# Mamba pairs: the decays' exponents brought by transfers and formed on ScalarE in place of TensorE broadcasts

## The chip, the cores and the metric

The kernel runs as one program on one core of a Trainium2 chip. The metric is the device time of one execution in microseconds (us); lower is better. Engines are named as in the profile: PE is TensorE (PEld its weight loads), DVE is VectorE, ACT is ScalarE, POOL is GpSimd, SP is SyncE, which only issues DMAs here.

## The reference, cut to what matters

Two layers run over four sequences of 512 tokens with 256 channels, all in float32. The first is causal attention with 16 heads beside a small linear layer. The second is a Mamba-2 block with 64 heads of 64 channels beside a gated feed-forward layer (FFN). The Mamba block is what the change touches:

```python
dA = dt_c * A ; cum = jnp.cumsum(dA, axis=2)              # within a chunk of time
diff = cum[:, :, :, None, :] - cum[:, :, None, :, :]      # cum_i - cum_j, never positive where i >= j
decay = jnp.exp(jnp.where(mask, diff, -inf))
scores = einsum(C_c, B_c) * decay * dt_c
Y_diag = einsum(scores, x_c)                              # inside the chunk
states = einsum(decay_states * dt_c, B_c, x_c)
new = chunk_decay * prev + st                             # state carried from chunk to chunk
Y_off = einsum(C_c, prev_states, exp(cum))                # from earlier chunks
hidden = (Y_diag + Y_off + D * x) * silu(gate)
```

The kernel does this algebra with chunks of 128 tokens, four to a sequence (`NT = 4`, `W = 512`).

## The kernel before

The four sequences run one after the other; sequence 0 is written out because it also splits every weight into a high and a low part and stores them, sequences 1 and 2 are one loop, and sequence 3 is written out. In each sequence come 16 attention heads, the attention output, a start of the Mamba block with the FFN (`mamba_start`), and then 32 pairs of Mamba heads (`NPAIR = 32`). Pairs run in a software pipeline written out by hand: each engine has its own `pair(n, ...)`, and order on an engine is the order of the code. Waits are on counted semaphores. A few counters begin above zero ("credits"), so that a buffer's first use doesn't wait.

PE's pair n does, in this order: `turn_x(n)` (four transposes), `project_x(n+1)` and `project_gate(n+1)` (six matmuls of 512 columns each), `off_block(n-1)` (C times the carried states), `spread_cum(n+1)`, `project_out(n-2)`, `mask_cum(n+1)`, `make_states(n)` and `in_block(n)`. `spread_cum` copies one head's row of `cum` to all 128 partitions by a matmul with a picking column (`pick`); `mask_cum` adds -1e10 above the diagonal, once ACT's `decays` has read the unmasked rows. In `decays` ACT takes exp of `cum` for the rows `grow` that scale the off-block result; in `mixes` it takes exp of the masked rows with `-cum_j` as bias, in eight instructions of 128 columns.

DVE's pair n does `base(n-1)` (D times x plus the in-block result), x times dt (line 1496), two products with `cb` (line 1484), convolution taps 1 and 2 of pair n+1 (line 1337), `off(n-1)` (line 1467: off-block result times `grow`), tap 3, `total_y` (line 1472), `gated` (line 1478), `conv_end` (line 1346) and `pair_gate` (line 1332). The taps begin when ACT's `tap_now` (line 1101, called by `pair_conv_start`) has read the result of `project_x`, and `conv_end` waits for ACT's `conv_tanh` (line 1106). POOL's pair n does `weigh_x` (line 531), `add_squares` (line 566), `carry_states` (lines 543 and 548) and `hid_low` (line 559), and in sequence 0 also `split_low` (line 523). SP brings the weights of pair n+2 and the output weights of pair n.

## Time and profile before

| | |
|---|---|
| Runs | 2166.64, 2167.99, 2168.57 us; median 2167.99 |
| Profiled execution | 2167.26 us, of which the span shown by the profile is 2165.5 us |
| TensorE clock granted | 0.988 of full speed, as a mean |
| Busy | PE 2007.6 us (93%), DVE 1610.2 (74%), ACT 1274.9 (59%), POOL 785.5 (36%) |
| DMA | 180.20 MB, mean 83 GB/s |

A busy share here is a mean over stages with different limits. The figures for PE are time in which some matmul was in flight, not time at its peak. Where two numbers stand in a row of the timeline, they are the start and the time taken, in us from the start of the span; a row with x2 or more merges neighbouring instructions of one line.

### The profile page before, as it was taken

To read this page: it belongs to the slowest core of one execution; us is meant where nothing else is said; L and a number is where in the kernel's file an instruction comes from. 1 tells how busy PE (TensorE), PEld (TensorE's weight loads), DVE (VectorE), ACT (ScalarE), POOL (GpSimd) and SP (SyncE) were. 2 spreads that over 40 slices of the span, in tenths; PEclk is the share of its full clock that TensorE was granted. 3 is DMA by queue.
4 is the path that set the end of the run, shared out by engine and by line. 5 is a ranking of instruction groups with operands and counts; after the bars stand their busy time and mean duration, and the time that the engine had idled before them with its cause. 6 is when DMAs were issued, how large, how long until landed. Compare 5 with 4: busy or idle time off the path is not lost.

```text
span 2165.5 us, 43621 instructions
## 1 busy us (share of the span) xinstructions
PE 2007.6 (93%) x12940; PEld 1652.1 (76%) x12940; DVE 1610.2 (74%) x2956; ACT 1274.9 (59%) x3110; POOL 785.5 (36%) x1128
## 2 busy tenths in 40 slices
PE   5999989999899998999989999999999999999997
PEld 4888577777688857777778885777778887677776
DVE  4774589999677458888867745888887773588886
ACT  3562388888555227777745513777774552477775
POOL 2210157777300014556530001556661000155565
PEclk9999999999999999999999999999999999999999
DMA  5330233333322002323322200232232220133321
GB/s 188 116 124 1 83 103 131 131 131 126 112 78 75 32 25 74 94 90 87 92 75 87 77 30 17 88 95 87 87 97 83 83 72 1 40 89 94 94 87 54
DMA packets 100366, 180.20 MB, mean 83 GB/s; under 512 B 8337, under 2 KB 30033, under 8 KB 100177
## 3 DMA queue, kind: packets, MB, share of 16 engines
q1 hardware_dynamic: 100304, 179.40, 26.3%
q8 instruction: 37, 0.61, 0.1%
q14 instruction: 25, 0.20, 0.0%
HBM read 139.52 MB, written 39.85 MB: 83 GB/s over the span
## 4 chain that ended last, share of the span: by engine, by line
PE 47%; issue 27%; ACT 11%; DVE 11%; POOL 2%; ACTq 1%; DVEq 1%; DMA 0%; POOLq 0%
PE bank L650 21%; DVE conv_acc L1337 5%; PE bank L893 4%; ACT conv_acc L1101 4%; PE bank L770 4%; ACT place L1183 4%; PE bank L868 3%; PE bank L876 3%; DVE y_in L1467 3%; PE bank L859 3%; PE bank L750 3%; PE bank L778 2%; ACT bank L1190 1%; PE bank L792 1%; DVE place L1472 1%
## 5 line engine op out<-in xcount | busy, mean ns | idle before, releaser
L650 PE MATMUL bank<-xn_r,w_r 128*128 128x512 f32 x2304 | 587.9, 404 | 18.9 <-issue 9.2
L650 PEld LDWEIGHTS bank<-xn_r,w_r 128*128 128x128 f32 x2304 | 421.9, 191 | 113.8 <-issue 24.7
L1337 DVE SCALAR_TENSOR_TENSOR conv_acc<-bank,conv_sb,conv_acc 128x511 f32<-128x511 f32 (+2 forms) x408 | 304.4, 746 | 97.9 <-ACT conv_acc L1101 80.2
L1190 ACT ACTIVATE bank<-bank,cum_neg 128x128 f32<-128x128 f32 x1024 | 288.1, 361 | 47.3 <-PE bank L859 44.2
L1031 ACT ACTIVATE place_r<-bank 128x512 fp32r<-128x512 f32 (+1 forms) x384 | 199.2, 563 | 177.7 <-PE bank L650 151.5
L1269 DVE TENSOR_TENSOR place_r<-bank,place_r 128x512 fp32r<-128x512 f32 (+1 forms) x384 | 231.0, 641 | 87.7 <-ACT place_r L1031 86.7
L650 PE MATMUL bank<-place_r 128*128 128x512 f32 (+3 forms) x1536 | 284.6, 333 | 5.3 <-DVE place_r L1269 4.5
L650 PEld LDWEIGHTS bank<-place_r 128*128 128x128 f32 x1536 | 236.9, 191 | 23.0 <-DVE place_r L1269 9.5
L543 POOL TENSOR_TENSOR carry<-state,dec 128x128 f32<-128x128 f32 x256 | 105.2, 411 | 407.1 <-ACT state L1026 385.6
L517 POOL TENSOR_TENSOR rstd<-var_eps,minus_half 128x4 f32<-128x4 f32 (+2 forms) x12 | 9.7, 807 | 665.9 <-DVE var_eps L1282 665.9
L1055 ACT ACTIVATE place<-bank,bias 128x512 f32<-128x512 f32 (+3 forms) x256 | 131.4, 526 | 161.0 <-DVE bias L1317 161.0
L1183 ACT ACTIVATE place<-bank 64x384 f32<-64x384 f32 x256 | 124.1, 485 | 164.4 <-DVE y_in L1467 162.9
L650 PEld LDWEIGHTS bank<-wo_r,place_r 128*128 128x128 f32 x1536 | 198.7, 188 | 16.9 <-POOL place_r L559 4.5
L650 PE MATMUL bank<-wo_r,place_r 128*128 128x256 f32 x1536 | 203.9, 282 | 6.0 <-POOL place_r L559 4.5
L559 POOL TENSOR_TENSOR place_r<-place,place_r 128x512 fp32r<-128x512 f32 x128 | 165.8, 1295 | 7.8 <-ACT place_r L1084 7.8
L566 POOL TENSOR_TENSOR sumsq<-sumsq,place 128x512 f32<-128x512 f32 x128 | 165.2, 1291 | 0.0
L1484 DVE TENSOR_TENSOR shared<-bank,cb 128x512 f32<-128x512 f32 x256 | 163.7, 681 | 0.0
L1101 ACT ACTIVATE conv_acc<-bank,conv_sb 128x512 f32<-128x512 f32 x136 | 106.0, 779 | 70.2 <-PE bank L650 60.3
L859 PE MATMUL bank<-ident_bf,causal_bf 128*128 128x512 bf16 x256 | 77.5, 384 | 70.4 <-ACT place L1183 70.1
L893 PE MATMUL bank<-shared,place 128*64 128x128 f32 x2048 | 140.1, 279 | 0.0
L1461 DVE SCALAR_TENSOR_TENSOR place<-place,d_sb,bank 128x512 f32<-128x512 f32 x128 | 95.4, 746 | 48.0 <-PE bank L893 48.0
L548 POOL TENSOR_TENSOR state<-state,carry 128x128 f32<-128x128 f32 x256 | 121.4, 474 | 20.1
(142 smaller groups left out, 3544.6 us busy)
## 6 DMA issues: line engine op xcount, KB each, us to landing
w_r<-pair_split SPq DMA_DIRECT2D x96, 512.0 KB, 4.3
w_r<-qkv_split SPq DMA_DIRECT2D x48, 512.0 KB, 4.0
wo_r<-out_split SPq DMA_DIRECT2D x96, 256.0 KB, 2.6
pair_split<-w_r SPq DMA_DIRECT2D x32, 512.0 KB, 3.3
qkv_split<-w_r SPq DMA_DIRECT2D x16, 768.0 KB, 3.8
w_r<-qkv_split SPq DMA_DIRECT2D x48, 256.0 KB, 3.1
raw<-in_w_pair SPq DMA_DIRECT2D x32, 256.0 KB, 3.5
out_split<-wo_r SPq DMA_DIRECT2D x32, 256.0 KB, 2.0
```

The lines of the kernel that those rows point to most:

```text
L559: pool.tensor_tensor(hid_r[:, par, 1, :], hid, hid_r[:, par, 0, :].bitcast(F32), ALU.subtract).then_inc(s_hid_split, 1)
L566: pool.tensor_tensor(sumsq[:], sumsq[:], square, ALU.add).then_inc(s_summed, 1)
L650: ins = mm(out, lhsT=w(a), rhs=m(b), start=(start and i == 0), stop=(stop and i == 2), **kw)
L859: mm(bank[3 + h][:].rearrange("p (t i) -> p t i", t=NT), lhsT=causal_bf[:], rhs=ident_bf[:].unsqueeze(1).to_broadcast([P, NT, P]), start=F ...
L893: ins = mm(bank[5][h * HD:(h + 1) * HD, c * P:(c + 1) * P], lhsT=x_dt[:, par, c, h * HD:(h + 1) * HD], rhs=mix[:, par, h, c * P:(c + 1) * ...
L1031: A(dst, src, ACT.Copy).then_inc(done, 1)
L1101: A(conv_acc[:], src, ACT.Identity, bias=conv_sb[:, ch, TAPS:TAPS + 1], scale=conv_sb[:, ch, TAPS - 1:TAPS]).then_inc(s_tap0, 1)
L1183: ins = A(grow[h * HD:(h + 1) * HD, par, 0:W - P], bank[3 + h][h * HD:(h + 1) * HD, P:W], ACT.Exp)
L1190: ins = A(bank[3 + h][:, c * P:(c + 1) * P], bank[3 + h][:, c * P:(c + 1) * P], ACT.Exp, bias=cum_neg[:, c, bass.ds(n * 2 + h, 1)])
L1269: tt(dst, src, high.bitcast(F32), ALU.subtract).then_inc(done, 1)
L1337: stt(out=conv_acc[:, back:W], in0=src[:, 0:W - back], scalar=conv_sb[:, ch, TAPS - 1 - back:TAPS - back], in1=conv_acc[:, back:W], op0=AL ...
L1484: return tt(mix[:, par, h, :], bank[3 + h][:], cb[:].rearrange("p t i -> p (t i)"), ALU.mult)
```

## The change

Rows of `cum` no longer go through PE. DVE writes the negated rows (`neg_cum`), SP stores them once per sequence to DRAM (`cum_save`), and for each pair SP loads the two heads' rows back, repeated over all 128 partitions (`spread_load`, 512 KB, into `spread`, which lies where the attention values lay). Eight ACT instructions form `relu(cum_j - cum_i)` for both heads (`spans`), one ACT instruction takes exp of minus that for both heads (`mixes`, 1024 columns into two neighbouring banks, `both`), and one forms exp(cum) (`growth`, 768 columns). The triangle's mask is now multiplied into `cb` once per sequence, and `pick`, `cum_r`, `spread_cum`, `mask_cum` and `decays` are gone.

The off-block result is now formed with C already scaled: POOL multiplies `c_grow` by C (`weigh_c`, 768 columns), and PE's `off_block` adds straight onto the in-block result in bank 5, in six matmuls of 64 output rows. So DVE's `off` and `total_y` are gone. The carrying of states moves from POOL (four instructions of 128 columns) to DVE (four of 64 columns, as the last step of its pair). The order on each engine changes with it:

```diff
 PE   pair(n):
     turn_x(b, n, par)
+    off_block(b, n - 1, 1 - par)
     project_x(b, n + 1, 1 - par)
     project_gate(b, n + 1, 1 - par)
-    off_block(b, n - 1, 1 - par)
-    spread_cum(b, n + 1, 1 - par)
+    make_states(b, n, par)
     project_out(b, n - 2, par, ...)
-    mask_cum(b, n + 1)
-    make_states(b, n, par)
     in_block(b, n, par)

 off_block:
-    pe.wait_ge(s_carried, (N + 1) * 4)
+    pe.wait_ge(s_carried, N * 2 + 4)
+    pe.wait_ge(s_c_grow, N + 1)
     for c in range(1, NT):
-        ins = mm(bank[2][:, (c - 1) * P:c * P], lhsT=state[:, c - 1, :], rhs=c_t[:, c * P:(c + 1) * P], start=True, stop=True)
+        for h in range(2):
+            ins = mm(bank[5][h * HD:(h + 1) * HD, c * P:(c + 1) * P], lhsT=state[:, c - 1, h * HD:(h + 1) * HD],
+                     rhs=c_grow[:, par, h, (c - 1) * P:c * P], start=False, stop=True, skip_group_check=True)

 SP:
+    def cum_save(b):
+        sp.wait_ge(s_cum_ev, b + 1)
+        sp.dma_start(cum_rows[bass.ds(b, 1), :, :].rearrange("b h w -> h (b w)"), neg_cum[0:MH, :]).then_inc(s_cum_saved, 16)
+        sp.wait_ge(s_cum_saved, b * 16 + 16)
+    def spread_load(b, n, par):
+        sp.wait_ge(s_mix_exp, b * NPAIR + n + 1)
+        sp.dma_start(spread[:, par, :], cum_rows[bass.ds(b, 1), bass.ds(n * 2, 2), :].rearrange("b h w -> b (h w)")
+                     .to_broadcast([P, 2 * W])).then_inc(spread_in[par], 16)
     pair_fetch(i * 2 + par + 2, par)
+    spread_load(b, i * 2 + par + 2, par)
     out_fetch(b, i * 2 + par, par)

 POOL pair(n):
     weigh_x(b, n, par)
     split_low(...)                       # sequence 0 only
-    add_squares(b, n - 2); carry_states(b, n)
+    weigh_c(b, n, par)
     hid_low(b, n - 1, 1 - par)
+    add_squares(b, n - 1)
+    def weigh_c(b, n, par):
+        pool.wait_ge(s_grow_ev, b * NPAIR + n + 1)
+        pool.tensor_tensor(c_grow[:, par, :, :], c_grow[:, par, :, :],
+                           c_t[:, P:W].unsqueeze(1).to_broadcast([P, 2, W - P]), ALU.mult).then_inc(s_c_grow, 1)

 ACT:
+    def spans(n, par):
+        act.wait_ge(spread_in[par], (N - par + 2) * 8)
+        act.wait_ge(s_mix_exp, N + 1)
+        for h in range(2):
+            for c in range(NT):
+                ins = A(span[par][:, h, c * P:(c + 1) * P], spread[:, par, h * W + c * P:h * W + (c + 1) * P], ACT.Relu,
+                        bias=cum_t[:, c, bass.ds(n * 2 + h, 1)])
+        ins.then_inc(s_span, 1)
+    def growth(n, par):
+        A(c_grow[:, par, :, :], spread[:, par, :].rearrange("p (h w) -> p h w", h=2)[:, :, P:W], ACT.Exp,
+          scale=-1.0).then_inc(s_grow_ev, 1)
+    def mixes(n, par):
+        act.wait_ge(s_span, N + 1)
+        act.wait_ge(s_mix_ready, N + 1)
+        A(both[:], span[par].rearrange("p h w -> p (h w)"), ACT.Exp, scale=-1.0).then_inc(s_mix_exp, 1)
 ACT  pair(n):
+    spans(n + 1, 1 - par)
+    act.wait_ge(s_off_done, N + 1)
+    growth(n + 1, 1 - par)
     pair_conv_start(b, n + 1)
     w_high(...)                          # sequence 0 only
+    hid_high(b, n - 1, 1 - par)
     gate_tanh(b, n + 1, 1 - par)
-    decays(n + 1); conv_tanh(K + n + 3); mixes(n + 1, 1 - par, 0)
-    copy_out(state[:].rearrange("p c q -> p (c q)"), bank[2][:, 0:W - P], s_state_ev)
-    mixes(n + 1, 1 - par, 1); hid_high(b, n - 1, 1 - par); squares(b, n - 1)
+    copy_out(state[:, 0, :], bank[2][:, 0:P], s_state_ev)
+    squares(b, n - 1)
+    conv_tanh(K + n + 3)
+    mixes(n + 1, 1 - par)
     out_high(n, par)                     # sequence 0 only

 DVE:
+    def mixed(par):
+        return tt(mix[:, par, :, :], both[:].rearrange("p (h w) -> p h w", h=2),
+                  cb[:].rearrange("p t i -> p (t i)").unsqueeze(1).to_broadcast([P, 2, W]), ALU.mult)
+    def carry_states(n):
+        dve.wait_ge(s_state_ev, N + 2)
+        for c in range(1, NT - 1):
+            if c > 1:
+                dve.wait_ge(s_carried, N * 2 + c + 1)
+            for h in range(2):
+                half = slice(h * HD, (h + 1) * HD)
+                ins = stt(out=state[:, c, half], in0=state[:, c - 1, half],
+                          scalar=dec[:, NT - 2 + c, bass.ds(n * 2 + h, 1)],
+                          in1=bank[2][:, c * P + h * HD:c * P + (h + 1) * HD], op0=ALU.mult, op1=ALU.add)
+            ins.then_inc(s_carried, 1)
 DVE  pair(n):
-    base(n - 1)
     x times dt
-    mixed(par, 0); mixed(par, 1); tap 1; tap 2; off(n - 1); tap 3; total_y(n - 1); gated(n - 1)
-    conv_end(n + 1); pair_gate(n + 1)
+    mixed(par); base(n - 1); gated(n - 1); tap 1; tap 2; tap 3
+    pair_gate(n + 1); conv_end(n + 1); carry_states(n)
     out_low(n - 1)                       # sequence 0 only
```

In `mamba_start` PE's first `spread_cum` and `mask_cum`, ACT's copy `cum_r` and DVE's low part of it are gone; ACT's `spans(0)` stands there, and `growth(0)` and `mixes(0)` wait for the FFN's output.

## Rows read from the trace of the kernel before

**Rows 1.** The page: the chain that ended last, by engine.

```profile
PE 47%; issue 27%; ACT 11%; DVE 11%; POOL 2%; ACTq 1%; DVEq 1%; DMA 0%; POOLq 0%
```

**Rows 2.** Line 1461 (`base`, once a pair) in sequences 0 and 3.

```profile
L1461 DVE SCALAR_TENSOR_TENSOR place<-place,d_sb,bank x32: 733/742/748, 280.8 to 570.9; 128x512 f32<-128x512 f32 x32
...
L1461 DVE SCALAR_TENSOR_TENSOR place<-place,d_sb,bank x32: 746/748/749, 1880.8 to 2148.8; 128x512 f32<-128x512 f32 x32
```

**Rows 3.** The chain from 1500 to 1518 us: start, time, what.

```profile
1499.73 0.56 DVE y_in L1467
...
1508.47 0.56 DVE y_in L1467
```

**Rows 4.** The timeline of one steady pair of sequence 2.

```profile
1503.99 3.02 PE L650 MATMUL bank<-xn_r,w_r 128*128 128x512 f32 x12
...
1505.95 0.78 ACT L1101 ACTIVATE conv_acc<-bank,conv_sb 128x512 f32<-128x512 f32 x1 [0.39 <-PE bank L650]
...
1506.85 0.83 PE L883 MATMUL bank<-c_t,state 128*128 128x128 f32 x6
1506.91 1.64 DVE L1337 SCALAR_TENSOR_TENSOR conv_acc<-bank,conv_sb,conv_acc 128x511 f32<-128x511 f32 x2 [0.56 <-ACT conv_acc L1101]
...
1507.43 0.70 PE L851 MATMUL bank<-cum_r,pick 128*128 128x512 f32 x2
...
1507.97 1.58 PE L650 MATMUL bank<-wo_r,place_r 128*128 128x256 f32 x12
...
1510.06 0.63 ACT L1106 ACTIVATE conv_th<-conv_acc 128x512 f32<-128x512 f32 x1
...
1510.09 0.60 PE L859 MATMUL bank<-ident_bf,causal_bf 128*128 128x512 bf16 x2 [0.54 <-ACT place L1183]
1510.18 0.69 DVE L1478 TENSOR_TENSOR place<-place 128x512 f32<-128x512 f32 x1
...
1510.53 0.83 PE L876 MATMUL bank<-shared,b_sb 128*128 128x128 f32 x6
1510.72 1.11 ACT L1190 ACTIVATE bank<-bank,cum_neg 128x128 f32<-128x128 f32 x4
1510.79 0.68 DVE L1346 SCALAR_TENSOR_TENSOR place<-conv_th,conv_acc 128x512 f32<-128x512 f32 x1
1511.29 1.09 PE L893 MATMUL bank<-shared,place 128*64 128x128 f32 x16
...
1512.32 0.66 PE L868 MATMUL bank<-ident,place 128*128 128x128 f32 x4
```

**Rows 5.** Groups by line and shape, whole span: busy us, mean ns, idle before.

```profile
L1190 ACT ACTIVATE bank<-bank,cum_neg 128x128 f32<-128x128 f32 x1024 | 288.1, 361 | 47.3 <-PE bank L859 44.2
...
L1484 DVE TENSOR_TENSOR shared<-bank,cb 128x512 f32<-128x512 f32 x256 | 163.7, 681 | 0.0
...
L1467 DVE TENSOR_TENSOR y_in<-bank,place 128x384 f32<-128x384 f32 x128 | 70.2, 549 | 18.2 <-PE bank L883 18.2
...
L523 POOL TENSOR_TENSOR w_r<-raw,w_r 128x768 fp32r<-128x768 f32 x16 | 29.3, 1833 | 122.4 <-ACT w_r L1047 122.4
...
L1069 ACT ACTIVATE xn_r<-xn_t 128x1024 fp32r<-128x1024 f32 x8 | 8.4, 1051 | 0.2
...
L1411 DVE SCALAR_TENSOR_TENSOR dt_tmp<-dt_raw 128x256 f32<-128x256 f32 x4 | 1.7, 424 | 0.1
```

**Rows 6.** The timeline in sequence 0: POOL beside DVE's `total_y`.

```profile
401.19 0.83 POOL L531 TENSOR_TENSOR shared<-place,dec 128x384 f32<-128x384 f32 x1
...
403.38 1.27 POOL L566 TENSOR_TENSOR sumsq<-sumsq,place 128x512 f32<-128x512 f32 x1
...
403.72 1.35 DVE L1472 TENSOR_TENSOR place<-place,y_in 128x384 f32<-128x384 f32 x1
```

**Rows 7.** DMA issues: KB each, median us from issue to landing.

```profile
w_r<-pair_split SPq DMA_DIRECT2D x96, 512.0 KB, 4.3
```

More of the change, by code:

```diff
@@ L131, in two_layers @@
         hid, y, square = (place[:, i * W:(i + 1) * W] for i in (6, 9, 10))
-        grow = place[:, 7 * W:9 * W].rearrange("p (a w) -> p a w", a=2)
+        span_b = sb("span_b", [P, 2 * W])
+        span = [t.rearrange("p (h w) -> p h w", h=2) for t in (place[:, 7 * W:9 * W], span_b[:])]
         place_r = sb("place_r", [P, 8 * W + 2 * NP], F32R)
@@ L430, in first_sequence @@
                     pair_load(n, n)
+                cum_save(0)
+                for n in range(2):
+                    spread_load(0, n, n)
                 for n in range(2):
@@ L466, in sequence @@
                     x_load(b + 1)
+                cum_save(b)
+                for n in range(2):
+                    spread_load(b, n, n)
                 with sp.Fori(0, NPAIR // 2 - 1) as i:
@@ L600, in sequence, with pair @@
                     normalised(b + 1)
-                def pair(n, par, ahead, before=2):
+                def pair(n, par, ahead, more=True, begin=False):
                     weigh_x(b, n, par)
-                    if ahead:
-                        pick_heads(b, n + 2, par)
-                        if first(b):
-                            split_low(NH + n + 2, par, 2 * D)
-                    elif not last and par == 0:
+                    if ahead and first(b):
+                        split_low(NH + n + 2, par, 2 * D)
+                    elif not ahead and not last and par == 0:
                         xn_low(b * 2 + 2)
-                    if before > 1:
-                        add_squares(b, n - 2)
-                    carry_states(b, n)
-                    if before > 0:
+                    weigh_c(b, n, par)
+                    if not begin:
                         hid_low(b, n - 1, 1 - par)
+                        add_squares(b, n - 1)
                 pool.wait_ge(s_dec_ready, b + 1)
-                pair(0, 0, True, before=0)
-                pair(1, 1, True, before=1)
+                pair(0, 0, True, begin=True)
+                pair(1, 1, True)
                 with pool.Fori(1, NPAIR // 2 - 1) as i:
@@ L622, in sequence @@
                 pair(NPAIR - 2, 0, False)
-                pair(NPAIR - 1, 1, False)
-                add_squares(b, NPAIR - 2)
+                pair(NPAIR - 1, 1, False, more=False)
                 hid_low(b, NPAIR - 1, 1)
@@ L1490, in pair @@
                     ch = n + 1 if isinstance(n, int) else bass.ds(n + 1, 1)
-                    if not begin:
-                        base, off, total_y, gated = tail(n - 1, 1 - par)
-                        dve.wait_ge(s_hid_ready, N)
-                        base()
                     dve.wait_ge(s_x_turned, N + 1)
@@ L1498, in pair @@
                        dt_sb[:, :, bass.ds(n * 2, 2)].unsqueeze(3).to_broadcast([P, NT, 2, HD]), ALU.mult).then_inc(s_xdt_ready, 1)
[L1499 to L1513 removed]
+                    dve.wait_ge(s_mix_exp, N + 3)
+                    mixed(par).then_inc(s_mix_ready, 1)
+                    if not begin:
+                        base, gated = tail(n - 1, 1 - par)
+                        dve.wait_ge(s_hid_ready, N)
+                        base()
                         gated()
                     if more:
[L1516 removed]
+                        conv_taps(K + n + 3, ch, bank[1])
                         if not begin:
@@ L1519, in pair @@
                         pair_gate(b, n + 1, 1 - par)
+                        conv_end(K + n + 3, xs[:, 1 - par, :])
+                    elif not last:
+                        qk_low(b + 1, 0)
+                    carry_states(n)
                     if not begin and first(b):
```

166 lines of the change are left out of this document (45 added, 121 removed).

## The prediction

> **What bounds the kernel now.** I read the page first: the chain that ended last goes 47% through PE, 11% each through ACT and DVE, and 27% is "issue", so no single engine bounds the kernel; the work hands on between engines [rows 1]. Then the line that runs once a pair. Its first and last starts give (570.9 - 280.8)/31 = 9.36 us a pair in sequence 0 and (2148.8 - 1880.8)/31 = 8.65 in sequence 3 [rows 2]; between neighbouring steps of the chain at 1500 us lie 8.74 us [rows 3]. So the 128 pairs hold some 1,110 us, half of the span, and a tenth of a us in each is 13 us. Last the timeline of one pair [rows 4]. The chain there is off-block result, DVE's `off`, ACT's `decays`, PE's mask, states, in-block, `turn_x`, `project_x`, ACT's `tap_now`, two taps, `off` again. The reader is to see that PE waits 0.54 us before the mask, and that `tap_now` begins only 1.96 us after the projections start (1505.95 - 1503.99), since it needs the first of the two.
>
> **PE.** Gone per pair: `spread_cum` 0.54 (1507.43 to 1507.97), the mask 0.44 (1510.09 to 1510.53) and the wait of 0.54 before it. `off_block` took 0.58 (1506.85 to 1507.43). It now has six matmuls of the shape of `in_block`, whose eight take 1.03 (1511.29 to 1512.32), so 0.77 [rows 4]. PE could do a pair in 8.74 - 0.54 - 0.54 - 0.44 + 0.19 = 7.41 us. That gain is only room: PE now stands still until `conv_end` lets `turn_x` go, and again until DVE, last in its pair, has carried the states, because `off_block` was moved ahead of the projections.
>
> **DVE.** Gone: `off` and `total_y`, 0.55 each [rows 5]. `mixed` as one product of 1024 columns: from 0.681 at 512 and 0.549 at 384 columns, 1.03 ns a column, so 1.21 in place of two at 0.64 apart, 0.07 less. Added: four carries of 64 columns. From 0.75 for a tap and 1.02 ns a column (0.684 at 512 against 0.424 at 256) each takes 0.29 [rows 4, 5]. Independent ones follow 0.2 apart; the second chunk waits for the first, and such a wait between two taps costs 0.14 (1.64 for two of 0.75). So 1.02 from the first to the next free slot and 1.10 to the last result. Bounds: 0.8 if the waits hide, 4 x (0.29 + 0.14) = 1.7 if nothing overlaps. I take 1.02 and 1.10, by the taps. DVE's own work is then some 7.9 us a pair.
>
> **ACT.** Gone: `decays`, eight exps and two thirds of the state copy. Added: eight `spans` of the shape of line 1190, which took 1.11 for four of 0.361, so 0.25 apart [rows 4, 5]: 2.0 us. They read SBUF, which this row does not; unoverlapped at 0.36 they are 2.9, and a still dearer price is the fourth rival. `growth` (768 columns) lies between 0.63 for 512 and 1.05 for 1024: 0.84; `mixes` is 1.05. ACT's own loop is `conv_tanh` 0.63, `mixes` 1.05, `spans` 2.0, `growth` 0.84, `tap_now` 0.78, a hand-over of 0.18 (1506.91 less the end of `tap_now`, 1506.73), three taps 2.53 and 0.05 back: 8.06 us, or 9.0 with the dear spans. It hides behind the loops below until a span costs more than 0.35. The Trainium skill, "ScalarE: Activation LUTs", section "Rules for kernel authors", speaks against this placement: relu and adds belong on VectorE. Its section "What ACT_TABLE_LOAD costs" gives an ACTIVATE with a pointer bias as 280 ns plus 0.833 ns a column, with 93 ns of overlap, so by estimate 0.294 apart; ACT's loop would be 8.4 us by that, and the sum the same.
>
> **POOL.** Gone: the four carries. Added: `weigh_c`, 768 columns, 1.83 by the row of that size [rows 5]. It follows `weigh_x`, 0.83 [rows 6]. `hid_low` and `add_squares` stay.
>
> **Where POOL meets DVE.** In sequence 0 `total_y` took 1.35 us where it takes 0.549 elsewhere; POOL's `add_squares` ran from 403.38 to 404.65, and `total_y`, started at 403.72, ended at 405.07, 0.42 after POOL let go [rows 5, 6]. Both inputs of `total_y` lie in SBUF. `mixed`, with one input in PSUM, keeps its mean of 0.681 over all 256 [rows 5]. Now `gated` (both inputs in SBUF, 0.69 [rows 4]) comes right behind `mixed` and `base`, and that is just when POOL is in `weigh_c`. The Trainium skill has this as a rule ("SBUF — State Buffer", section "SBUF: two separate sides"): VectorE with two SBUF inputs and GpSimd share a port pair, and the loser blocks for the whole instruction. By that rule, the trace agrees.
>
> **The steady pair after, two loops.** By way of POOL, from the start of x times dt: 0.68, hand-over 0.18, `weigh_x` 0.83, `weigh_c` 1.83, rest of `gated` 0.56 (0.42 + 128 columns), less 0.07 overlap, taps 2.53, `conv_tanh` 0.63 with an estimated 0.04 on each side, `conv_end` 0.61 (1510.18 to 1510.79 for its neighbour), carries 1.02: 8.88 us. By way of PE, from the last carry: 0.05, `off_block` 0.77, then 1.96 to `tap_now`, 0.78, 0.18, taps 2.53, 0.71, 0.61, carries 1.10: 8.69 us. Against 8.74 the first is 0.14 longer. Hidden behind them: the transfer. `spread_load` can go when `mixes(n)` is done and is needed when `mixes(n+1)` is done, a pair later; a load of the same 512 KB lands in 4.3 [rows 7], and even behind a weight load of the same size it has 1 to 2 us to spare.
>
> **Sequence 0.** `split_low` now stands between `weigh_x` and `weigh_c` and waits for ACT, so `gated` meets no POOL work, but `conv_end` and `out_low` do, by 0.1 to 0.4. I take the PE loop, 8.69, plus 0.3: 9.0 against 9.36.
>
> **The sum.** Sequences 1 to 3: 90 pairs x 0.14 = +12 us. Sequence 0: 31 x (9.0 - 9.36) = -11. Ends of the four sequences: DVE's last steps lose 0.55 + 0.55 ahead of the last `hid`, partly waited for elsewhere, and at the start the first `spans` and `growth` stand before `tap_now` where ACT was idle; together -3 (between -6 and +2). Net -2 on a span of 2165.5, hence 2163.5; with the 1.8 us around the span 2165.3, and the median of the runs lies 0.7 above the profiled execution: 2166 us. A difference below 0.2% (4 us) can't be told from no change with this kernel.
>
> **Rivals.**
> First, no lock (faster). POOL's product may be cheaper or earlier, or `gated` may slip in between; then the PE loop rules, with carries at 0.8 it is 8.39, and sequence 0 gives its 11: 90 x -0.35 - 11 - 3 = -45, so 2123 us; with carries at 1.1 it is 90 x -0.05 - 14 = -19, so 2149. For it: the PE loop is only 0.19 shorter. Against: `weigh_c` holds the port at 1.7 to 3.5 us and `gated` is ready at 2.5. Chance 0.22, decided by whether `gated` takes over 1 us.
> Second, the carries don't overlap (slower). At 1.7 instead of 1.1, both loops grow by 0.6: 121 pairs x 0.6 = +73, so 2239; half of that, 2200, is the likelier size. Each needs a register for its scalar address, as the taps do. Every 0.1 past 1.1 costs 12 us, so it decides from 1.15 on. Chance 0.2.
> Third, the transfer is late (slower). 128 readers of one 4 KB row may be slower than 128 rows. If it lands 1 us past its slack, 121 us: 2287. It decides from some 6 us of landing. Chance 0.07.
> Fourth, spans at 0.45 apart: ACT's loop becomes 9.66, +0.78 in 121 pairs, 2260; it decides from 0.36 on. Chance 0.06.
> My forecast, the sum above with its own range of 2149 to 2185, has the other 0.45.
>
> **Numbers.** Of the forecast's 0.45 about 0.15 lie over 4 us faster, 0.16 within, 0.14 slower. With the rivals: faster 0.15 + 0.22 = 0.37, same 0.17, slower 0.46. The range goes from 2128 to 2225; it leaves out the cheapest carries without lock and the late transfer and dear spans.
>
> **What would show it.** In the profile after: `gated` near 1.5 us in sequences 1 to 3 and 0.69 in sequence 0; the four carries spanning 1.1 us; spans 0.25 apart with no wait for the DMA; PE idle before `turn_x` and `off_block`, its sum down by some 100 us; the pair at 8.9 in sequences 1 to 3 and 9.0 in sequence 0. Wrong would be: PE's idle time ended by a DMA or ACT, `tap_now` begun later than 3 us into the pair, or carries far from 1.1.

## The result and the profile after

The changed kernel took 2193.65 us (median of 4 runs, 2188.87 to 2196.36); the kernel before, beside it, 2168.28. The ratio is 1.0115, with a 95% interval from 1.0095 to 1.0135: slower by 25 us. The profiled execution is the fastest of the four, 2188.87 us with a span of 2187.1, so the two spans compared below differ by 2187.1 - 2165.5 = 21.6 us. One of the four executions of e1 below had a granted clock of 0.557, where the others had 0.970 to 0.972, and took 3093.52 us; it is left out of e1's time.

The page of the changed kernel: busy time by engine, and the chain that ended last (for before: the table above and [rows 1]).

```profile
PE 1935.1 (88%) x13196; PEld 1581.5 (72%) x13196; DVE 1669.4 (76%) x3080; ACT 1358.3 (62%) x3106; POOL 797.7 (36%) x616
...
PE 37%; issue 26%; DVE 18%; ACT 12%; POOL 2%; DVEq 2%; ACTq 1%; DMA 0%; POOLq 0%
```

PE is busy 72.5 us less than before and the kernel is slower: the reader is to see that PE's share of the chain falls from 47 to 37% while DVE's rises from 11 to 18%. Work was taken from an engine whose busy time did not set the pair.

The groups of the whole span for `gated` (L1451), half of the `spans` (L1157), the carries (L1469), `off_block` (L861) and `turn_x` (L844): busy us, mean ns, idle before and who ended it.

```profile
L1451 DVE TENSOR_TENSOR place<-place 128x512 f32<-128x512 f32 x128 | 168.5, 1316 | 8.8 <-DVE place L1444 5.4
L1157 ACT ACTIVATE span_b<-place_r,cum_t 128x128 f32<-128x128 f32 x512 | 155.8, 387 | 0.0
...
L1469 DVE SCALAR_TENSOR_TENSOR state<-state,dec,bank 128x64 f32<-128x64 f32 x512 | 119.6, 274 | 17.6 <-ACT state L1000 0.9
L861 PE MATMUL bank<-shared,state 128*64 128x128 f32 x1536 | 115.2, 286 | 43.5 <-DVE state L1469 36.5 <-POOL shared L557 7.0
...
L844 PE MATMUL bank<-ident,place 128*128 128x128 f32 x512 | 84.4, 288 | 146.7 <-DVE place L1329 145.3 <-DVE x L1426 1.4
```

Ahead of `turn_x` PE now stands idle for 145.3 us until `conv_end`. Before (L868, the same four transposes) it stood idle for 13.6 us in all, 12.1 of them put down by the profile to `pair_gate` (L1332):

```profile
L868 PE MATMUL bank<-ident,place 128*128 128x128 f32 x512 | 83.3, 285 | 13.6 <-DVE place L1332 12.1 <-DVE x L1443 0.8
```

`off_block` waits 36.5 us until the carries. `gated` has a mean of 1.32 us, nearly twice its 0.69 of [rows 4]. Its own view by stretch (duration in ns as min/median/max, first and last start), for sequence 0, 1 and 3, says where:

```profile
L1451 DVE TENSOR_TENSOR place<-place x27: 691/692/694, 306.3 to 536.4; 128x512 f32<-128x512 f32 x27
...
L1451 DVE TENSOR_TENSOR place<-place x31: 693/1483/1639, 820.0 to 1094.3; 128x512 f32<-128x512 f32 x31
...
L1451 DVE TENSOR_TENSOR place<-place x30: 1341/1575/1925, 1896.4 to 2161.8; 128x512 f32<-128x512 f32 x30
```

I measured the pair as the distance between starts of x times dt (line 1496 before, 1480 after), as a mean over the 26 pairs in the middle of each sequence, in us:

| | seq. 0 | seq. 1 | seq. 2 | seq. 3 |
|---|---|---|---|---|
| before | 9.09 | 8.76 | 8.75 | 8.75 |
| changed | 8.85 | 9.10 | 9.10 | 9.11 |

From this the time can be booked. The loops of sequences 1 to 3, with some 27 such distances each, give 81 x 0.35 = +28 us, and sequence 0 gives 27 x -0.24 = -6.6. The remainder, 21.6 - 28 + 6.6, is about zero, and consists of larger parts of both signs: the first two distances of a sequence grew by 1.9 to 4.1 us together (in sequence 1 from 7.24 and 8.40 to 8.28 and 9.96), the third by 1.0 and 1.5 in sequences 2 and 3, while the last distance shrank by 1.2 to 1.5 in three sequences, and what lies before, between and behind the four sequences of pairs is 10.9 us shorter in sum.

One steady pair, in the timeline of the changed kernel (start, time taken, what; in brackets the idle time before it and what ended it):

```profile
1503.36 1.08 DVE L1469 SCALAR_TENSOR_TENSOR state<-state,dec,bank 128x64 f32<-128x64 f32 x4
...
1503.57 0.65 PE L844 MATMUL bank<-ident,place 128*128 128x128 f32 x4 [1.35 <-DVE place L1329]
...
1504.36 0.69 DVE L1480 TENSOR_TENSOR place<-bank,dt_sb 128x512 f32<-128x512 f32 x1
...
1504.49 0.88 PE L861 MATMUL bank<-shared,state 128*64 128x128 f32 x12 [0.28 <-DVE state L1469]
...
1505.30 3.06 PE L648 MATMUL bank<-xn_r,w_r 128*128 128x512 f32 x12
1505.32 0.83 POOL L550 TENSOR_TENSOR shared<-place,dec 128x384 f32<-128x384 f32 x1 [2.43 <-DVE place L1480]
...
1506.11 1.85 POOL L557 TENSOR_TENSOR shared<-shared,c_t 128x768 f32<-128x768 f32 x1
1506.88 1.63 DVE L1451 TENSOR_TENSOR place<-place 128x512 f32<-128x512 f32 x1
1507.29 0.78 ACT L1075 ACTIVATE conv_acc<-bank,conv_sb 128x512 f32<-128x512 f32 x1 [0.65 <-PE bank L648]
...
1508.43 2.52 DVE L1320 SCALAR_TENSOR_TENSOR conv_acc<-bank,conv_sb,conv_acc 128x511 f32<-128x511 f32 x3
...
1510.52 1.27 POOL L570 TENSOR_TENSOR sumsq<-sumsq,place 128x512 f32<-128x512 f32 x1
...
1510.99 0.63 ACT L1080 ACTIVATE conv_th<-conv_acc 128x512 f32<-128x512 f32 x1 [0.64 <-DVE conv_acc L1320]
...
1511.65 0.69 DVE L1329 SCALAR_TENSOR_TENSOR place<-conv_th,conv_acc 128x512 f32<-128x512 f32 x1
1512.27 1.07 DVE L1469 SCALAR_TENSOR_TENSOR state<-state,dec,bank 128x64 f32<-128x64 f32 x4
...
1513.59 0.69 DVE L1480 TENSOR_TENSOR place<-bank,dt_sb 128x512 f32<-128x512 f32 x1 [0.24 <-issue]
```

`weigh_c` (L557) runs from 1506.11 to 1507.96. `gated` starts in it, at 1506.88, and ends at 1508.51, 0.55 us after POOL has let go. The three taps stand behind it, though their input is there at 1508.07 (`tap_now`, L1075, 1507.29 + 0.78). The pair from 1504.36 to 1513.59 is 9.23 us; its neighbours have 8.99.

At the start of a sequence (here pair 1 of sequence 1) PE stands still for 3.32 us before `turn_x`, and the six projections behind it take 4.62 us in place of 3.06:

```profile
816.78 0.65 PE L844 MATMUL bank<-ident,place 128*128 128x128 f32 x4 [3.32 <-DVE place L1329]
...
818.40 4.62 PE L648 MATMUL bank<-xn_r,w_r 128*128 128x512 f32 x12
```

In the stretch from 817 to 822 us PE's granted clock (the figure after POOL's busy time, as a share of full speed) is 0.66 as a mean, so part of it ran at 1.2 GHz and the rest at 2.4; what PE did before it fell was to wait. In the same 5 us of the kernel before it is 1.00.

```profile
817.00:822.00 5.00, 4.84 (x25) 3.68 (x24) 4.33 (x7) 3.52 (x10) 2.62 (x2) 0.66 0.50 162
```

### The profile page after: what moved, and what is told of

It reads as the page before. It is cut to its first block, busy times and chain, and to the rows that moved or that the text cites. A ratio compares the mean times of both kernels' runs of the same rounds, so it can differ in the third digit from the quotient of the medians.

```text
span 2187.1 us, 43967 instructions
## 1 busy us (share of the span) xinstructions
PE 1935.1 (88%) x13196; PEld 1581.5 (72%) x13196; DVE 1669.4 (76%) x3080; ACT 1358.3 (62%) x3106; POOL 797.7 (36%) x616
## 4 chain that ended last, share of the span: by engine, by line
PE 37%; issue 26%; DVE 18%; ACT 12%; POOL 2%; DVEq 2%; ACTq 1%; DMA 0%; POOLq 0%
PE bank L648 18%; DVE conv_acc L1320 12%; ACT conv_acc L1075 4%; PE bank L861 4%; DVE state L1469 3%; ACT conv_th L1080 3%; PE bank L776 2%; PE both L648 2%; PE bank L768 2%; PE bank L748 2%; PE both L768 2%; ACT span_b L1157 2%; ACT place L1157 1%; ACT shared L1163 1%; DVEq L1320 1%
## 5 line engine op out<-in xcount | busy, mean ns | idle before, releaser
L557 POOL TENSOR_TENSOR shared<-shared,c_t 128x768 f32<-128x768 f32 x128 | 236.4, 1847 | 0.0
L550 POOL TENSOR_TENSOR shared<-place,dec 128x384 f32<-128x384 f32 x128 | 107.6, 841 | 301.5 <-DVE place L1480 259.8
L844 PE MATMUL bank<-ident,place 128*128 128x128 f32 x512 | 84.4, 288 | 146.7 <-DVE place L1329 145.3
L648 PE MATMUL bank<-place_r 128*128 128x512 f32 (+3 forms) x960 | 193.5, 342 | 5.3 <-DVE place_r L1252 4.5
L844 PEld LDWEIGHTS bank<-ident,place 128*128 128x128 f32 x512 | 54.4, 142 | 176.5 <-DVE place L1315 119.8
L1451 DVE TENSOR_TENSOR place<-place 128x512 f32<-128x512 f32 x128 | 168.5, 1316 | 8.8 <-DVE place L1444 5.4
L648 PEld LDWEIGHTS bank<-place_r 128*128 128x128 f32 x960 | 152.0, 190 | 23.2 <-DVE place_r L1252 9.5
L1075 ACT ACTIVATE conv_acc<-bank,conv_sb 128x512 f32<-128x512 f32 x136 | 105.9, 779 | 90.0 <-PE bank L648 82.8
L1157 ACT ACTIVATE span_b<-place_r,cum_t 128x128 f32<-128x128 f32 x512 | 155.8, 387 | 0.0
L1157 ACT ACTIVATE place<-place_r,cum_t 128x128 f32<-128x128 f32 x512 | 155.7, 387 | 0.0
L1457 DVE TENSOR_TENSOR shared<-both,cb 128x1024 f32<-128x1024 f32 x128 | 155.3, 1213 | 0.0
L861 PE MATMUL bank<-shared,state 128*64 128x128 f32 x1536 | 115.2, 286 | 43.5 <-DVE state L1469 36.5
```

Source lines behind the costliest of these rows:

```text
L557: pool.tensor_tensor(c_grow[:, par, :, :], c_grow[:, par, :, :], c_t[:, P:W].unsqueeze(1).to_broadcast([P, 2, W - P]), ALU.mult).then_inc( ...
L648: ins = mm(out, lhsT=w(a), rhs=m(b), start=(start and i == 0), stop=(stop and i == 2), **kw)
L861: ins = mm(bank[5][h * HD:(h + 1) * HD, c * P:(c + 1) * P], lhsT=state[:, c - 1, h * HD:(h + 1) * HD], rhs=c_grow[:, par, h, (c - 1) * P:c ...
L1075: A(conv_acc[:], src, ACT.Identity, bias=conv_sb[:, ch, TAPS:TAPS + 1], scale=conv_sb[:, ch, TAPS - 1:TAPS]).then_inc(s_tap0, 1)
L1157: ins = A(span[par][:, h, c * P:(c + 1) * P], spread[:, par, h * W + c * P:h * W + (c + 1) * P], ACT.Relu, bias=cum_t[:, c, bass.ds(n * 2 ...
L1451: tt(hid, y, gate[:, par, :], ALU.mult).then_inc(s_hid_ready, 1)
```

## The experiments

All times are medians; a ratio is to the kernel before on the same chip, with its 95% interval. On that scale the changed kernel has 1.0115.

**e1, GpSimd's two products exchanged.**

```diff
 POOL pair(n):
+    weigh_c(b, n, par)
     weigh_x(b, n, par)
     ...
-    weigh_c(b, n, par)
```

> Theory, the lock bounds the steady pair: with POOL's product of C placed before weigh_x, it runs while VectorE is in its carries, gated comes back from 1.5 us to 0.69, and the first tap starts some 0.2 to 0.4 us earlier. The steady pair of sequences 1 to 3 goes from 9.10 to about 8.8 us (81 such pairs, -24 us, about 2168), where the loop through TensorE takes over. Rival, the loop through TensorE bounds alone, as the chain of waits draws it, and gated has slack: no change, 2190 us. Rival, the block only moves to conv_end, the other operation with two SBUF inputs: no change, with conv_end above 1 us.

Measured: 2326.76 us, ratio 1.0725 [1.0703, 1.0746]. `gated` fell to a mean of 0.71 us, and `conv_end` rose to 1.81. Timeline of a steady pair:

```profile
1507.04 1.81 POOL L557 TENSOR_TENSOR shared<-shared,c_t 128x768 f32<-128x768 f32 x1
...
1507.21 2.18 DVE L1329 SCALAR_TENSOR_TENSOR place<-conv_th,conv_acc 128x512 f32<-128x512 f32 x1
...
1509.53 0.65 PE L844 MATMUL bank<-ident,place 128*128 128x128 f32 x4 [2.32 <-DVE place L1329]
```

The block did not go away, it changed its victim: `conv_end` started 0.17 us behind `weigh_c` and ended 0.54 us after it. There it costs much more than at `gated`, since `turn_x` waits for `conv_end` (idle 2.32 us); in sequences 1 and 2 the pairs took 9.97 and 10.48 us in turn. So the place of POOL's work decides the price of the block, and my price for this rival was too low, because I had not counted `turn_x`.

**e2, half of the carries left out.** The two into the third chunk are gone, so what chunk 0's state adds to chunk 3 is missing from the output. ACT copies the states of all three chunks in place of one (0.48 us for 0.26).

```diff
-    for c in range(1, NT - 1):
-        if c > 1:
-            dve.wait_ge(s_carried, N * 2 + c + 1)
+    for c in range(1, 2):
```

> Leaves out the carry into the third chunk, two of the four VectorE instructions, and copies all three chunks on ScalarE instead of one. Theory, the loop through POOL and gated bounds: VectorE's next step, x times dt, still waits for the four transposes behind conv_end, so only 0.1 to 0.2 us a pair are won, 2190 to about 2172 us. Rival, the loop through TensorE bounds: off_block starts 0.5 us earlier and the pair loses 0.5 us, about 2130 us.

Measured: 2194.21 us, ratio 1.0112 [1.0095, 1.0128]. In sequence 0 the pair fell from 8.85 to 8.48 us. In the others it did not fall but rose from 9.10 to between 9.19 and 9.24; `gated` kept its mean of 1.32 us, and the mean of `conv_end`, which POOL can hold up too, went from 0.77 to 0.94. So the time that did not change is a sum of some -10 us in sequence 0 and +9 in the others, and neither of the two expected times came. It separates the two loops all the same: the carries are on the path in sequence 0 (the loop by way of PE), and taking them away gains nothing in sequences 1 to 3.

**e3, the first convolution started before the first spans.**

```diff
 ACT pair(n):
+    if begin: pair_conv_start(b, n + 1)
     spans(n + 1, 1 - par); growth(n + 1, 1 - par)
-    pair_conv_start(b, n + 1)
+    if not begin: pair_conv_start(b, n + 1)
```

> Only in the first pair of each sequence, ScalarE takes the convolution's start before the spans and growth of pair 1. Theory, the first pairs cost 2 to 4 us more than before because the taps wait for eight spans and growth, and the TensorE idle of 3.3 us behind it lets the granted clock fall: the first two intervals shrink by 1 to 3 us in each of the four sequences and some of the low-clock stretches near their starts vanish, -4 to -14 us, about 2181. Rival, the mixes of pair 1 come later by as much and take it back: no change.

Measured: 2195.98 us, ratio 1.0117 [1.01, 1.0134]; in sequence 1 the first two distances were 8.31 and 10.59, where the changed kernel has 8.28 and 9.96. The slow starts of the sequences are not due to `tap_now` standing behind `spans`; this idea fell. The trace shows why: the taps were done at 816.01 us, but ACT was still busy with `spans`, `growth`, `gate_tanh` and the state's copy, and began `conv_tanh` only at 817.27. The rival, that the work moved behind comes later by as much, holds.

**e4, spans in four instructions of 256 columns.** The odd chunks get the bias of the even ones, so the decays within them are others.

```diff
-    for c in range(NT):
-        ins = A(span[par][:, h, c * P:(c + 1) * P], spread[:, par, h * W + c * P:h * W + (c + 1) * P], ACT.Relu,
+    for c in range(0, NT, 2):
+        ins = A(span[par][:, h, c * P:(c + 2) * P], spread[:, par, h * W + c * P:h * W + (c + 2) * P], ACT.Relu,
```

> Forms the spans in four instructions of 256 columns instead of eight of 128, so that odd chunks get the bias of the even one before them; ScalarE has about 0.7 us less to do in each pair. Theory, ScalarE has room in the steady pair: no change there, and 0.5 to 1 us won at each sequence's start, 2187 us. Rival, ScalarE's own loop bounds: 0.7 us a pair less, about 2110 us.

Measured: 2196.22 us, ratio 1.0131 [1.0108, 1.0153]; the pairs had 8.85 and 9.10 as before. ACT's `spans` have room in the steady pairs of the changed kernel. Not so in the first pair of a sequence: the first distance fell by 0.74 us in all four (8.37, 7.54, 8.00 and 7.30 in place of 9.11, 8.28, 8.74 and 8.04), which is what the four wider `spans` save (1.69 us for 2.43). So ACT's own work sets the first distance; later distances and the stretches between sequences took the gain back.

**e5, y in PSUM.** `base` writes its sum back over the off-block product in bank 5 and `gated` reads it there.

```diff
-    pe.wait_ge(s_base_done, N + 1)
+    pe.wait_ge(s_hid_ready, N + 1)
 ...
-    stt(out=y, in0=xs[:, par, :], ...)
+    stt(out=bank[5][:], in0=xs[:, par, :], ...)
-    tt(hid, y, gate[:, par, :], ALU.mult)
+    tt(hid, bank[5][:], gate[:, par, :], ALU.mult)
```

> From the changed kernel, base (L1444) writes its sum back over the off-block product in PSUM and gated (L1451) reads it there, so that gated has one input in SBUF instead of two; nothing else moves but two waits of TensorE, which wait for gated in place of base. In the profile after, gated took 0.69 us in sequence 0 and 1.48 to 1.57 in the others, where it lies beside GpSimd's weigh_x and weigh_c. Theory (VectorE with two SBUF inputs and GpSimd's pair of weighings hold each other up, and this loop of 9.10 us sets sequences 1 to 3): gated falls to about 0.7 us in all sequences; as conv_end (L1329) still has two SBUF inputs and has no weighing beside it, the pair of sequences 1 to 3 falls from 9.10 to the 8.85 that sequence 0 has, 0.25 x 27 x 3 = 20 us, and the time from 2194 to about 2173, the kernel before's time. Rival 1 (the loop over TensorE sets all sequences): no change, 2190 to 2197. Rival 2 (the weighings meet another instruction of VectorE in place of gated, as conv_end in the earlier run): gated at 0.7, a longer conv_end or mixed, and the pair at 9.1 or above.

Measured: 2164.21 us, ratio 0.9981 [0.9972, 0.999]. The groups of `gated` and `turn_x`:

```profile
L1451 DVE TENSOR_TENSOR place<-bank,place 128x512 f32<-128x512 f32 x128 | 88.5, 692 | 8.8 <-DVE bank L1444 5.4
...
L844 PE MATMUL bank<-ident,place 128*128 128x128 f32 x512 | 84.3, 288 | 119.3 <-DVE place L1329 117.9 <-DVE x L1426 1.4
```

`gated` fell from 1.32 to 0.69 us over all 128, with `weigh_c` still beside it and still at 1.85. The pair of sequences 1 to 3 fell from 9.10 to 8.76, and sequence 0 stayed at 8.85. 81 x 0.35 = 28 us is what this one place of a tile cost; the gain of 29 us (1.0115 less 0.9981) is that. It is 9 us more than I expected, since the pair fell past the 8.85 of sequence 0. Sequence 0, where `gated` wasn't held before either, is the control. The slowdown was this block; without it the change is worth -0.2%.

**e6, conv_tanh's result in PSUM as well.**

```diff
-    conv_tanh(K + n + 3)
+    conv_tanh(K + n + 3, bank[1][:])
-    conv_end(K + n + 3, xs[:, 1 - par, :])
+    conv_end(K + n + 3, xs[:, 1 - par, :], bank[1][:])
```

> The edit of e5 and besides, in the loop over pairs, conv_tanh writes its result to PSUM and conv_end (L1329) reads it there, so that no instruction of VectorE in the loop over pairs has two full tiles in SBUF as inputs while GpSimd works. Theory as in e5: gated 0.7 us, conv_end at its shortest (0.61 us or a little under) in both parities where the profile after has 0.78 in one of them; pair in sequences 1 to 3 at about 8.8 and in sequence 0 at 8.7 to 8.85: 2163 to 2170. Rival (TensorE's loop is the bound as soon as the hold-up is gone): 8.85 in all sequences, 2173. Rival 2 (reading and writing PSUM is slower than SBUF): conv_tanh and conv_end each get longer by 0.1 or more, and the pair stays at 8.9 to 9.1.

Measured: 2165.84 us, ratio 0.9984 [0.9975, 0.9993], the same as e5. Sequences 1 to 3 gained a little (8.72), as `conv_end` is now 0.69 in all pairs, but sequence 0 went from 8.85 to 9.15. Its timeline shows what I had left out: `out_low` (L1434), which only sequence 0 has, also has both full inputs in SBUF.

```profile
409.43 1.08 DVE L1469 SCALAR_TENSOR_TENSOR state<-state,dec,bank 128x64 f32<-128x64 f32 x4
...
410.33 1.26 POOL L570 TENSOR_TENSOR sumsq<-sumsq,place 128x512 f32<-128x512 f32 x1
410.42 1.45 DVE L1434 SCALAR_TENSOR_TENSOR wo_r<-raw_out,norm_sb,wo_r 128x256 fp32r<-128x256 f32 x1
...
411.80 0.68 DVE L1480 TENSOR_TENSOR place<-bank,dt_sb 128x512 f32<-128x512 f32 x1
```

`out_low` started 0.09 us behind `add_squares` and took 1.45 us, and x times dt, its neighbour on DVE, came that much later. In e5 it had a median of 0.494 us and started first, here it has 1.143. With one hold-up gone, the engines' phases shifted and the next instruction of that kind was hit.

**e7, e6 and half of the carries left out** (the edit of e2, with the same part of the output missing).

> The edits of e6, and the two carries into the third chunk of each pair left out (the copy of the state takes in all chunks as they are, so the part of the output that hangs on chunk 0 in chunk 3's state is missing). With the hold-up still there this gave nothing in sequences 1 to 3 (9.21, e2) and 0.37 us of a pair in sequence 0. Theory (two loops lay side by side: the one over VectorE and GpSimd, 9.10, and the one over TensorE and the carries, 8.85 or a little less; e6 took the first away): now the carries are on the path in all sequences, and the pair falls from e6's by 0.3 to 0.4 us in all four: 2163 - 0.35 x 27 x 4 = about 2125. Rival (another loop, of VectorE's own work or of ScalarE's, is just under): less than 0.1 us of a pair, 2155 to 2170.

Measured: 2111.87 us, ratio 0.9735 [0.972, 0.975]. The pair is 8.35 us in sequences 1 to 3 and 8.45 in sequence 0. The same cut gained nothing in sequences 1 to 3 in e2; once the block is gone, the loop by way of PE and the carries sets every sequence. The time fell further than expected, since e6's own sequence 0 was slow: some 20 of the 54 us lie there.

**e8, another order on three engines,** on top of e6 and with all work in place.

```diff
 PE   pair(n):
     turn_x(b, n, par)
-    off_block(b, n - 1, 1 - par)
     project_x(b, n + 1, 1 - par)
+    off_block(b, n - 1, 1 - par)
     project_gate(b, n + 1, 1 - par)
 ACT  pair(n):
     spans(n + 1, 1 - par)
-    growth(n + 1, 1 - par)
     pair_conv_start(b, n + 1)
+    growth(n + 1, 1 - par); gate_tanh(b, n + 1, 1 - par)
     hid_high(b, n - 1, 1 - par)
-    gate_tanh(b, n + 1, 1 - par)
 DVE  pair(n):
-    base(); gated(); tap 1; tap 2; tap 3
+    base(); tap 1; gated(); tap 2; tap 3
```

> The edits of e6, all work in place, and the order within a pair changed: TensorE forms the off-block product between the projections for x and for the gate of the next pair and not ahead of both, so the projections no longer wait for ScalarE's spans and VectorE's mixed; ScalarE forms growth and gate_tanh of the next pair behind conv_start; VectorE puts gated behind the first tap of the convolution. Theory (each of the loops is a chain over three engines, and the carries can be taken off it by giving TensorE other work before it needs them): the pair is set by ScalarE's own 7.9 to 8.2 us of work, 8.0 to 8.4 us, and the time is 2097 to 2115. Rival 1 (carries, turn_x and conv_end still follow one another, and gate_tanh comes later by what TensorE gains): 8.6 to 8.8, 2150 to 2170. Rival 2 (the first pairs of each sequence and dips of the granted clock grow as the pairs shrink): pair at 8.1 in its best stretches, but 2130 to 2150.

Measured: 2084.76 us (5 runs, 2083.91 to 2085.71), ratio 0.9612 [0.9599, 0.9625]: 3.9% below the kernel before, and the fastest version with all work in place. Pairs take 8.08 us in sequences 1 to 3 and 8.33 in sequence 0. The timeline of a steady pair:

```profile
1440.62 0.60 ACT L1082 ACTIVATE bank<-conv_acc 128x512 f32<-128x512 f32 x1
...
1441.16 1.01 ACT L1173 ACTIVATE both<-span_b 128x1024 f32<-128x1024 f32 x1
1441.26 0.69 DVE L1332 SCALAR_TENSOR_TENSOR place<-bank,conv_acc 128x512 f32<-128x512 f32 x1
...
1442.08 0.65 PE L844 MATMUL bank<-ident,place 128*128 128x128 f32 x4 [0.50 <-DVE place L1332]
1442.11 2.43 ACT L1159 ACTIVATE place<-place_r,cum_t 128x128 f32<-128x128 f32 x8
...
1442.49 1.64 PE L648 MATMUL bank<-xn_r,w_r 128*128 128x512 f32 x6
...
1444.06 0.88 PE L861 MATMUL bank<-shared,state 128*64 128x128 f32 x12
1444.46 0.78 ACT L1077 ACTIVATE conv_acc<-bank,conv_sb 128x512 f32<-128x512 f32 x1
...
1445.16 0.76 DVE L1447 SCALAR_TENSOR_TENSOR bank<-place,d_sb,bank 128x512 f32<-128x512 f32 x1 [0.46 <-PE bank L861]
1445.82 0.74 DVE L1323 SCALAR_TENSOR_TENSOR conv_acc<-bank,conv_sb,conv_acc 128x511 f32<-128x511 f32 x1
...
1446.48 0.68 DVE L1454 TENSOR_TENSOR place<-bank,place 128x512 f32<-128x512 f32 x1
...
1447.08 1.63 DVE L1323 SCALAR_TENSOR_TENSOR conv_acc<-bank,conv_sb,conv_acc 128x510 f32<-128x510 f32 x2
...
1448.74 0.60 ACT L1082 ACTIVATE bank<-conv_acc 128x512 f32<-128x512 f32 x1 [0.22 <-DVE conv_acc L1323]
```

`off_block` (1444.06) finds its states carried long before: over the span it waits 0.2 us for them in place of 36.5. I had expected 2097 to 2115; the pairs of sequences 1 to 3 were within my range, and the sequences' starts came out better.

That the pairs were in the range is luck in part, for ACT's own work, which I had named as the bound, is not it. ACT goes from `conv_tanh` to `mixes`, `spans` and `tap_now` (L1077) without a gap, but `tap_now` ends at 1445.24 and the first tap starts at 1445.82, 0.58 us later; in e5, where the taps do wait for `tap_now`, they follow it by 0.17. So some 0.4 us are to spare there. The first tap stands behind `base`, and `base` had waited 0.46 us for `off_block`. The chain without slack is `conv_tanh` (1440.62), `conv_end` (1441.26), `turn_x` (1442.08), `project_x`, `off_block` (1444.06), `base` (1445.16), taps and `gated`, `conv_tanh` (1448.74): 8.12 us. In every second pair DVE's own queue is nearly as long, and the gap before `base` is only about 0.1 us. Sequence 0 still has one hold-up: `out_low` has a median of 0.87 us.

**e9, e8's order with the two tiles back in SBUF** (the edits of e5 and e6 undone, nothing else).

> The order of e8 with its two edits of place undone: base writes y to SBUF and gated reads it there, conv_tanh writes conv_th in SBUF and conv_end reads it there. Nothing else differs from e8 (but TensorE's wait for base in place of gated). In e8's profile gated began at 1446.48 us, 0.02 us after GpSimd's weigh_c had ended (1446.46), so it meets hardly any of it; but conv_end (1441.26) began 0.13 us after add_squares (1441.13 to 1442.40). Theory (any VectorE instruction with two full inputs in SBUF is held until GpSimd's instruction ends, wherever the order puts it): gated 0.7 to 0.9 us, conv_end 1.3 to 1.7 in place of 0.69, and as conv_end lets turn_x go, the pair grows by 0.5 to 0.9: 8.08 to 8.6 to 9.0, time 2130 to 2170. Rival (with the new order the pairs of instructions slip past each other, or the hold-up falls on slack): under 0.1 us a pair, 2085 to 2095. Then the gain of e8 would be the order's alone.

Measured: 2206.76 us, ratio 1.0165 [1.0148, 1.0182]; pairs of 9.15 us in all sequences. The theory holds, and it costs more than I had put: some 120 us (5.5%) hang on where two tiles lie. `conv_end` (L1332) has a mean of 1.44 us in place of 0.69:

```profile
1462.43 1.26 POOL L570 TENSOR_TENSOR sumsq<-sumsq,place 128x512 f32<-128x512 f32 x1
...
1462.61 1.64 DVE L1332 SCALAR_TENSOR_TENSOR place<-conv_th,conv_acc 128x512 f32<-128x512 f32 x1
...
1464.38 0.65 PE L844 MATMUL bank<-ident,place 128*128 128x128 f32 x4 [1.70 <-DVE place L1332]
```

It starts 0.18 us into `add_squares` and ends 0.56 us after it; `turn_x` waits 1.70 us.

**e10, e8 with gated ahead of all taps.**

> As e8, but VectorE does base and gated ahead of all three taps, as the changed kernel does; TensorE's and ScalarE's new order and both edits of place are kept. In e8 gated (0.68 us) lies between the first tap and the second. Theory (the order on TensorE is what e8 gained by, since it took off_block and the carries out of the way of the projections): the taps wait for off_block by way of base, as base now holds up gated and then the taps by nothing more than in e8; pair 8.1 to 8.3, time 2085 to 2110. Rival (gated ahead of the first tap puts 0.6 us into ScalarE's loop from conv_start to conv_tanh, which e8 runs at its limit): no, since three taps and gated stand in that loop in either order, and the sum stays; it would be shown by a pair of 8.6 or more, over 2145.

Measured: 2130.21 us, ratio 0.9809 [0.9793, 0.9826]; pairs of 8.53, 0.45 above e8's. This was outside my expectation (8.1 to 8.3), and the reason that I gave against it ("the sum stays") is wrong. Timeline:

```profile
1467.31 0.78 ACT L1077 ACTIVATE conv_acc<-bank,conv_sb 128x512 f32<-128x512 f32 x1
...
1467.95 0.76 DVE L1447 SCALAR_TENSOR_TENSOR bank<-place,d_sb,bank 128x512 f32<-128x512 f32 x1
...
1468.89 0.69 DVE L1454 TENSOR_TENSOR place<-bank,place 128x512 f32<-128x512 f32 x1 [0.19 <-DVE bank L1447]
...
1469.50 2.52 DVE L1323 SCALAR_TENSOR_TENSOR conv_acc<-bank,conv_sb,conv_acc 128x511 f32<-128x511 f32 x3
...
1472.06 0.60 ACT L1082 ACTIVATE bank<-conv_acc 128x512 f32<-128x512 f32 x1 [0.84 <-DVE conv_acc L1323]
```

From the start of `base` to `conv_tanh` are 1472.06 - 1467.95 = 4.11 us, in e8 1448.74 - 1445.16 = 3.58. The instructions are the same. But `gated` needs `base`'s result (here DVE is idle for 0.19 us before it, as in 28 of the 128 pairs, and for 0.03 to 0.04 in the others, where independent neighbours overlap by 0.08), each tap needs the tap before it, and three taps in a row take 2.52 us; in e8 the first tap, `gated` and the second tap each start 0.60 to 0.66 us behind the one before. Two instructions that don't depend on one another, put between those that do, hide the hand-over. As a mean over the steady pairs of sequences 1 to 3 the stretch is 4.01 us against 3.58, and these 0.43 us are nearly the 0.45 of the pair. The first tap starts 1.3 to 1.4 us after `tap_now` has ended, so ACT doesn't bind this one either. From e6 to e8 the pair of sequences 1 to 3 lost 0.64 us (8.72 to 8.08); DVE's order is worth 0.45 of it, and the orders of PE and ACT together 0.19. No run takes these two apart.

**e11, e8 and half of the carries left out** (the same part of the output missing as in e2).

> As e8, with the two carries into the third chunk of each pair left out (the state copy takes in all chunks as they are, so the output lacks what chunk 0's state adds to chunk 3). The same cut gave 0.37 us of a pair on e6 (e7). Theory (in e8 TensorE does project_x before it needs the carried states, so the carries are off TensorE's path; they still stand in VectorE's own queue ahead of x times dt): x times dt could start 0.5 us sooner, but ScalarE's own loop (conv_tanh to conv_tanh: 8.12 and 8.05 us, with no idle time between mixes, spans and conv_start) sets the pair; gain under 0.15 us a pair, 2070 to 2085. Rival (VectorE's own work sets e8's pair): 0.3 to 0.5 us a pair, 2025 to 2050.

Measured: 2081.32 us, ratio 0.9586 [0.957, 0.9602]. The pairs of sequences 1 to 3 stay at 8.09 us, and only lose their alternation (8.43 and 7.76 in sequences 1 and 2 of e8); sequence 0 gains 0.09. The carries, worth 0.37 us of a pair in e7, are off the path, as expected. That ACT's loop sets the pair, as the expectation has it, this run doesn't show: the first tap again starts 0.55 to 0.59 us after `tap_now` has ended, and `base` now waits for `off_block` in every pair (0.41 to 0.46 us). This speaks for the chain over `conv_end`, `turn_x`, `project_x`, `off_block` and `base`. No run cuts one of them alone.

## Why the prediction was right and wrong

The forecast was 2166 us, no change; the time is 2193.65, within its range of 2128 to 2225, but slower by 1.15%, clear of noise. The mechanisms were right, and one sum of sizes was off.

**The step that failed** is "8.88 us" for the loop by way of POOL, and with it "Against 8.74 the first is 0.14 longer". Measured: 9.10, so 0.35 longer. In the two pairs of the timeline the terms read as follows. From x times dt to the first tap 4.07 us (1504.36 to 1508.43) where the working gives 4.01: the hand-over to `weigh_x` is 0.27 and not 0.18. From the taps to the carries 3.84 (1508.43 to 1512.27) as forecast with 3.85, but 3.92 in every second pair, where `conv_end` meets the end of `add_squares` and takes 0.78. From the carries to the next x times dt 1.32 us in one pair and 1.00 in the other, where I had 1.02 for both: in every second pair DVE is idle for 0.24 us before x times dt, released by nothing but its own issue; that is where the loop over two pairs goes back (39 times in sequences 1 to 3, 8.5 us in all). The prediction gave the loop's way back no price. Means: +0.06, +0.03 and +0.14, together 0.23 where 0.22 are missing. Over 81 pairs this is some 17 us of the 24 by which the sum of -2 missed the 21.6; sequence 0 has 4 of the rest and the ends 3. Another 4 us are no part of the sum: the median lies 4.8 us above the profiled execution, where I had added 0.7.

**Where POOL meets DVE** was right, to the numbers: `gated` at 0.692 in sequence 0 and 1.48 to 1.58 in the others. e5 shows that this is the cause and not only a companion, e1, e6 and e9 that the same happens to whichever instruction of that kind is there. The rule of the Trainium skill, "SBUF — State Buffer", section "SBUF: two separate sides" (a VectorE instruction with two SBUF inputs and a GpSimd instruction exclude each other for the whole of it), agrees with all four, and `mixed` and the taps, with one input in PSUM, kept their times beside POOL. One thing is less than the section says: the held instruction is not blocked as a whole, since it ends 0.54 to 0.56 us after POOL lets go where alone it takes 0.69.

**The loop by way of PE**, 8.69, was right: e5, in which the block is gone, has 8.76 in sequences 1 to 3, and the taps there follow `tap_now` by 0.17 us. That this loop sets the pair then is shown by e7, with `conv_tanh` moved besides. `off_block` took 0.88 us rather than 0.77. **Sequence 0** was put at 9.0 by adding 0.3 for `conv_end` and `out_low` meeting POOL; it has 8.85, since `conv_end` lost 0.15 there (a median of 0.836) and `out_low`, at 0.495, nothing (-6.6 us in place of -11, as the kernel before has 9.09 in the loop, and not the 9.36 that I took from the first and last starts of `base`, whose last one stands in the tail behind the pairs).

**The ends** came to about 0 in place of -3, but not by the steps given: the starts lost some 14 us and the ends of sequences and the stretches between them gave that back. That the total is near is luck. The first distance hangs on ACT's work before `conv_tanh`, not on what stands before `tap_now`, as the prediction had it (e4, and e3's trace). The second is longer, in sequence 1, in two places: `tap_now` begins 3.01 us after the projections start (818.40 to 821.41), in the stretch with a granted clock of 0.66, and 1.99 in the steady pair; and `conv_end`, beside `add_squares`, takes 1.27 us. No run takes these apart.

**Carries**: 1.08 us for four, forecast 1.02 to 1.10; the second rival didn't come. **Spans**: eight took 2.43 us, 0.29 apart, not the 0.25 that I took from line 1190. The estimate by the Trainium skill, "ScalarE: Activation LUTs", section "What ACT_TABLE_LOAD costs" (0.294 apart), was the better one, and one instruction took 0.387 us, as that section's formula gives for 128 columns. It changed nothing in the steady pairs of the changed kernel (e4), and by the timeline of e8 ACT's loop has some 0.4 us to spare there too. **The transfer**: 512 KB landed in 4.6 us, and no wait of ACT was ended by it. **PE's sum** fell by 72.5 us and not by 100: `off_block` is 0.11 longer, 14 us, and the projections 11 us longer in sum, in part at the lower clock.

**The rivals.** The first, no lock, was put at 2149 with carries at 1.1; e5 made it true and gave 2164, because the pairs there have 8.76 rather than 8.69, sequence 0 gave 6.6 us and not 11, and the starts and ends cost some 4.5 us in place of giving 3. What the chances got wrong is that I set the forecast on a sum with 0.14 us in it, when terms that no row showed (the loop's way back) were of that size.
